# Second attention: q, k and v contracted in three parts of 64 rows, with paired 64-row passes

### What does this kernel compute?

```python
h = h + _L1_attn_ref(_layernorm(h, axis=-1), w_q, w_k, w_v, w_o, b_o)

def _L1_attn_ref(x, w_q, w_k, w_v, w_o, b_o):
    HEADS, DIM_HEAD = (12, 64)
    SCALE = math.sqrt(DIM_HEAD)
    q = _split_heads(x @ w_q)          # x is (images, 36, 192), w_q (192, 768)
    k = _split_heads(x @ w_k)
    v = _split_heads(x @ w_v)
    scores = jnp.einsum('bhnd,bhmd->bhnm', q, k) / SCALE
    attn = jax.nn.softmax(scores, axis=-1)
    h = jnp.einsum('bhnm,bhmd->bhnd', attn, v)
    H = h.transpose(0, 2, 1, 3).reshape(x.shape[0], x.shape[1], HEADS * DIM_HEAD)
    return H @ w_o + b_o
```

### What was edited?

The width of 192 is contracted in three parts of 64 rows. For q and k, two chunks (one of q, one of k) are made together in two banks: a full pass of 128 rows for each, and then two passes of 64 rows, one on the upper and one on the lower half of the rows, next to each other in program order. The same is done for the two halves of the values. The weights are laid out for this by twelve loads in place of one. The four sets of q and k become two pairs, each with one wait ahead of it and one signal behind it that counts two; the loop over tiles is unrolled on TensorE. The scores of two banks, whose heads lie in opposite halves of the rows, alternate between the banks, and the mask comes from a one-hot product over 64 rows. The order of work on ScalarE and VectorE in the attention is the same as before.

```diff
+    def load_attention(eng):
+        q, k, v = 0, INNER[1], 2 * INNER[1]
+        for p, lo, hi, row, c, qk, vs in ((0, 0, KD, 0, 0, q, v), (0, KD, 128, 0, 1, q, v),
...
-    TURN = ((KD, KD), (128, HALF))
+    TURN = ((KD, KD), (128, HALF), (128, HALF), (128, HALF))
...
-            sp.dma_start(araw[1], a1_w).then_inc(s_attw[1], 16)
+            load_attention(sp)
...
                 def project_qk(g, q):
-                    if l == 1 and q < 2:
-                        wait_from(pe, a["ve"], g)
-                    elif l == 1:
-                        pe.wait_ge(a["qkl"], sets * g + q - 1)
                     for j in range(3):
                         n = 3 * q + j
                         for c in range(2):
-                            mm = product(ps[:, 4 + q % 2, j * G:(j + 1) * G],
+                            mm = product(ps[:, 4 + q, j * G:(j + 1) * G],
...
+                def project_pair(g, r):
+                    if r:
+                        pe.wait_ge(a["qkl"], sets * g + 2)
+                    else:
+                        wait_from(pe, a["ve"], g)
+                    right = [x[:, :, bass.ds(g * G, G)] for x in (xh, xl)]
+                    outs = [[ps[:, 4 + u, j * G:(j + 1) * G] for u in range(2)] for j in range(3)]
+                    left = [[w[:, :, (3 * r + j) * 128:(3 * r + j + 1) * 128] for w in (ph, pl)] for j in range(3)]
+                    for j in range(3):
+                        product_pair(outs[j], left[j], right, j == 0)
+                    for j in range(2):
+                        product_halves(outs[j], left[j], right, False)
+                    product_halves(outs[2], left[2], right, True).then_inc(a["qkp"], 2)
+
+                def project_values(g):
+                    pe.wait_ge(a["qkl"], sets * (g + 1))
+                    left = [x[:, :, bass.ds(g * G, G)] for x in (xh, xl)]
+                    right = [m[:, :, QK_COLS:P_COLS] for m in (ph, pl)]
+                    for u in range(2):
+                        for n, (y, z) in enumerate(((0, 0), (0, 1), (1, 0))):
+                            nc.tensor.matmul(ps[:G, 4 + u, 0:V_COLS], left[y][:, u, :], right[z][:, u, :],
+                                             start=n == 0, stop=False, skip_group_check=True)
+                    for n, (y, z) in enumerate(((0, 0), (0, 1), (1, 0))):
+                        for u, rows in ((0, slice(HALF, 128)), (1, slice(0, HALF))):
+                            mm = nc.tensor.matmul(ps[:G, 4 + u, 0:V_COLS], left[y][rows, 1 - u, :], right[z][rows, 2, :],
+                                                  start=False, stop=n == 2, skip_group_check=True)
+                    mm.then_inc(a["vp"], 1)
...
                     else:
+                        halves = [(b, slice(hd * (b % 2), hd * (b % 2 + 1))) for b in banks]
+                        for b, rows in halves:
+                            nc.tensor.matmul(ps[:G, b, 0:w], imageb[rows, :], otherb[rows, :, :], start=True, stop=False,
+                                             skip_group_check=True)
                         for j in range(3):
-                            for b in banks:
-                                head = head_of(l, 3 * b + j)
...
+                            for n, (x, y) in enumerate(((qkh, qkh), (qkh, qkl), (qkl, qkh))):
+                                for b, rows in halves:
...
                     if more:
-                        for q in range(2):
-                            if not first:
-                                pe.wait_ge(a["cte"], 2 * g - 1 + q)
-                            project_qk(g + 1, q)
+                        if not first:
+                            pe.wait_ge(a["cte"], 2 * g)
+                        project_pair(g + 1, 0)
                     if not first:
                         project_out(g - 1)
                     for i in range(ng):
                         turn_probs(g, i)
-                        if more:
-                            project_qk(g + 1, 2 + i)
+                        if more and i == 0:
+                            project_pair(g + 1, 1)
                     for i in range(ng):
                         mix(g, i)
-                        if more and i == 1:
-                            project_v(g + 1)
+                    if more:
+                        project_values(g + 1)
...
-                    with pe.Fori(1, NT - 1) as g:
+                    for g in range(1, NT - 1):
                         body(g, True)
```

More of the change, by code:

```diff
@@ L86 @@
 C_MASK = C_COUNT + 1
-C_ALL = C_MASK + 4 * G
+C_IMAGE = C_MASK + G
+C_OTHER = C_IMAGE + G
+C_ALL = C_OTHER + G
 def shape_constants():
@@ L103, in shape_constants @@
     other = image[:, None] != image[None, :]
-    c[:G, C_MASK:] = np.tile(np.where(other, MASKED, 0.0), (1, 4))
+    c[:G, C_MASK:C_MASK + G] = np.where(other, MASKED, 0.0)
+    for r in range(PER):
+        for row in (r, HALF + r):
+            c[row, C_IMAGE:C_IMAGE + G] = image == r
+            c[row, C_OTHER:C_OTHER + G] = np.where(image == r, 0.0, MASKED)
     return c
@@ L128, in program @@
     identb = sb("identb", [G, G], BF16)
-    maskb = sb("maskb", [G, 4 * G], BF16)
+    maskb = sb("maskb", [G, 4, G], BF16)
+    imageb = sb("imageb", [128, G], BF16)
+    otherb = sb("otherb", [128, 3, G], BF16)
     zero = sb("zero", [128, 6 * D])
@@ L154, in program @@
     shift = sb("shift", [G, NT])
-    W_COLS = (2 * 384 + INNER[0], 3 * INNER[1])
-    ah, al = sb("ah", [128, 2, W_COLS[1]], F16), sb("al", [128, 2, W_COLS[1]], F16)
+    W_COLS = 2 * 384 + INNER[0]
+    QK_COLS, V_COLS = INNER[1], INNER[1] // 2
+    P_COLS = QK_COLS + V_COLS
+    at_hi, at_lo = sb("at_hi", [128, PIECES * P_COLS], F16), sb("at_lo", [128, PIECES * P_COLS], F16)
+    ah, al = (m[:, 0:2 * W_COLS].rearrange("p (c n) -> p c n", c=2) for m in (at_hi, at_lo))
+    ph, pl = (m[:, :].rearrange("p (q n) -> p q n", q=PIECES) for m in (at_hi, at_lo))
     wo = sb("wo", [128, 6, D])
@@ L174, in program @@
     ctxT = work[:, o_ctxT:o_ctxT + 6 * G].rearrange("p (j t) -> p j t", j=6)
-    araw = [work[:, 0:2 * w].rearrange("p (c n) -> p c n", c=2) for w in W_COLS]
+    araw = [work[:, 0:2 * W_COLS].rearrange("p (c n) -> p c n", c=2),
+            work[:, 0:PIECES * P_COLS].rearrange("p (q n) -> p q n", q=PIECES)]
     kdh = big[:, 0:6 * G].bitcast(F16).rearrange("p (c h t) -> p c h t", c=3, h=4)
@@ L318, in load_gate @@
             eng.dma_start(to[split:128, c, :], src[0:128 - split, 1, :]).then_inc(s_gatew, 16)
+    def load_attention(eng):
+        q, k, v = 0, INNER[1], 2 * INNER[1]
+        for p, lo, hi, row, c, qk, vs in ((0, 0, KD, 0, 0, q, v), (0, KD, 128, 0, 1, q, v),
+                                          (1, 0, KD - HALF, HALF, 0, k, v + V_COLS), (1, KD - HALF, 128, 0, 1, k, v + V_COLS),
+                                          (2, 0, HALF, 0, 0, k, v + V_COLS), (2, HALF, 128, KD - HALF, 1, q, v)):
+            eng.dma_start(araw[1][lo:hi, p, 0:QK_COLS], a1_w[row:row + hi - lo, c, qk:qk + QK_COLS]
+                          ).then_inc(s_attw[1], 16)
+            eng.dma_start(araw[1][lo:hi, p, QK_COLS:P_COLS], a1_w[row:row + hi - lo, c, vs:vs + V_COLS]
+                          ).then_inc(s_attw[1], 16)
     def product_pair(outs, left, right, start):
@@ L499, in split_attention @@
             def split_attention(l):
-                pool.wait_ge(s_attw[l], 16)
+                pool.wait_ge(s_attw[l], 16 * (1, 12)[l])
                 if l:
                     pool.wait_ge(A[0]["out"], NT)
-                split(ah[:, :, 0:W_COLS[l]], al[:, :, 0:W_COLS[l]], araw[l], s_att_split)
+                split((ah, ph)[l], (al, pl)[l], araw[l], s_att_split)
             split_attention(0)
@@ L585, in turn @@
                         pe.wait_ge(n_xt, NT * i + t - 3)
-                    w, step = TURN[i % 2]
+                    w, step = TURN[i]
                     for c in range(2):
@@ L612, in project_v @@
                 def project_v(g):
[L613 to L620, removed]
+                    for c in range(2):
+                        mm = product(ps[:G, V_BANK[0], 0:D], [x[:, c, bass.ds(g * G, G)] for x in (xh, xl)],
+                                     [m[:, c, 768:768 + D] for m in (ah, al)], c == 0, c == 1)
@@ L629, in scores @@
                     w = IN_BANK[l] * G
-                    for b in banks:
-                        nc.tensor.matmul(ps[:G, b, 0:w], identb[:, :], maskb[:, 0:w], start=True, stop=False,
+                    if l == 0:
+                        nc.tensor.matmul(ps[:G, i, 0:w], identb[:, :], maskb[:, :, :], start=True, stop=False,
                                          skip_group_check=True)
-                    if l == 0:
                         for n, (x, y) in enumerate(((qkh, kdh), (qkh, kdl), (qkl, kdh))):
@@ L638, in scores @@
                     else:
+                        halves = [(b, slice(hd * (b % 2), hd * (b % 2 + 1))) for b in banks]
+                        for b, rows in halves:
```

(33 more changed lines are left out.)

### What does the profiler show before the change?

How to read it: one execution, slowest core, us unless ns; L and a number is a source line. 1 busy time by engine, 2 the same in 40 slices (tenths; PEclk the granted TensorE clock), 3 DMA queues, 4 the chain that set the end, 5 groups by cost and what they waited for, 6 DMA issues and landing times.

```text
span 996.8 us, 20616 instructions
## 1 busy us (share of the span) xinstructions
PE 767.8 (77%) x7632; PEld 631.6 (63%) x7632; DVE 531.4 (53%) x1148; ACT 337.1 (34%) x664; POOL 156.6 (16%) x140
## 2 busy tenths in 40 slices
PE   4872577788779599999987689999985039999930
PEld 1672466666545488898954468888864028888830
DVE  2537667776552756446324466666655325545412
ACT  1221344444301255445311144444332125554400
POOL 2337000000038600000062000000000530000034
PEclk9986678877599799999999789999985559999975
DMA  6762000000222278777520000000000357878622
GB/s 160 212 224 63 1 2 0 0 0 1 96 75 57 70 216 228 216 220 220 162 61 23 1 1 1 0 0 0 0 1 0 91 145 229 239 228 231 179 66 71
DMA packets 43125, 94.45 MB, mean 95 GB/s; under 512 B 7940, under 2 KB 20372, under 8 KB 42955
## 3 DMA queue, kind: packets, MB, share of 16 engines
q1 hardware_dynamic: 37322, 80.88, 28.8%
q0 software_dynamic: 5760, 13.02, 4.2%
HBM read 80.98 MB, written 12.88 MB: 94 GB/s over the span
## 4 chain that ended last, share of the span: by engine, by line
PE 53%; DVE 21%; issue 8%; DMA 6%; ACT 5%; POOL 4%; SPq 1%; DVEq 0%; ACTq 0%; POOLq 0%
PE ps L845 13%; PE ps L577 8%; PE ps L323 7%; PE ps L332 7%; PE ps L326 6%; PE ps L797 4%; DMA big<-w 3%; DVE mx L1241 2%; DVE work L1248 2%; POOL slots L522 2%; DVE big L1195 2%; POOL big L533 2%; DMA shared<-xcol 2%; PE ps L560 2%; DVE work L1253 2%
## 5 line engine op out<-in xcount | busy, mean ns | idle before, releaser
L845 PE MATMUL ps<-wd,hb 128*96 128x192 f32 (+1 forms) x768 | 131.8, 329 | 0.0
L845 PEld LDWEIGHTS ps<-wd,hb 128*96 128x96 f32 (+1 forms) x768 | 117.5, 156 | 8.8 <-issue 2.4
L1155 DVE SCALAR_TENSOR_TENSOR shared<-wraw,shared 128x768 f16<-128x768 f32 x99 | 105.6, 1069 | 26.7 <-ACT shared L910 24.8
L522 POOL DMA_INDIRECT slots<-xn,slot_i x44 | 43.4, 987 | 455.7 <-DVE slot_i L1403 442.9
L533 POOL DMA_INDIRECT big<-slots,slot_i x44 | 44.0, 1000 | 325.6 <-SPq L454 312.8
L910 ACT ACTIVATE shared<-wraw 128x768 f16<-128x768 f32 x99 | 82.6, 836 | 20.8 <-DMA wraw<-e_wa 20.2
L1479 DVE SCALAR_TENSOR_TENSOR xgl<-ps,xgh 128x384 f16<-128x384 f32 (+1 forms) x32 | 16.8, 524 | 128.6 <-ACT xgh L1034 128.5
L323 PE MATMUL ps<-xgh,shared 128*128 128x192 f16 (+1 forms) x384 | 78.0, 246 | 1.4 <-DVE xgl L1479 1.2
L326 PE MATMUL ps<-xgh,shared 128*128 128x192 f16 (+1 forms) x384 | 77.3, 244 | 0.0
L577 PE MATMUL ps<-xh,ah 128*128 (+1 forms) x396 | 65.0, 219 | 5.0 <-ACT work L941 2.9
L947 ACT ACTIVATE work<-work 108x432 f32<-108x432 f32 (+1 forms) x55 | 34.9, 635 | 92.6 <-DVE work L1248 92.4
(11 more groups left out here) (199 smaller groups left out, 2048.5 us busy)
## 6 DMA issues: line engine op xcount, KB each, us to landing
wraw<-e_wa SPq DMA_DIRECT2D x64, 288.0 KB, 3.4
wd<-e_wd SPq DMA_DIRECT2D x32, 576.0 KB, 4.2
wraw<-e_wa SPq DMA_DIRECT2D x64, 192.0 KB, 3.8
wraw<-e_wa SPq DMA_DIRECT2D x64, 96.0 KB, 3.3
shared<-xcol SPq DMA_DIRECT2D x11, 408.4 KB
slots<-zero POOLq DMA_DIRECT2D x7, 576.0 KB, 4.3
big<-w SPq DMA_DIRECT2D x4, 907.5 KB
work<-a_w SPq DMA_DIRECT2D x1, 2304.0 KB, 8.7
```

Of the source, the lines that this page charges most:

```text
L522: nc.gpsimd.indirect_dma_start(out=slots_dram, out_offset=bass.IndirectOffsetOnAxis(ap=slot_i[:rows, k, t:t + 1], axis=0), in_=xn[:rows, t ...
L845: mm = nc.tensor.matmul(ps[:BT[l], 6 + s, j * D:(j + 1) * D], hb[:, s, o:o + BT[l]], wd[:, s, q, :], start=q == 0, stop=q == HC - 1)
L1155: nc.vector.scalar_tensor_tensor(out=wal[s][:, p, :], in0=wraw[:, p, :], scalar=W_SCALE, in1=wah[s][:, p, :], op0=ALU.mult, op1=ALU.subtra ...
```

### How fast was the old version?

| what | us |
|---|---|
| median of three runs (998.11 to 1000.53) | 999.2 |
| the profiled execution, its own time | 998.67 |
| the profiled execution, its span | 996.8 |
| TensorE busy in the span | 767.8 |
| VectorE busy in the span | 531.4 |
| ScalarE busy in the span | 337.1 |
| eight inner tiles of the second attention, 616.8 to 731.7 | 114.9 |
| TensorE busy in those 114.9 us, at granted clock 1.00 | 109.1 |
| VectorE busy in those 114.9 us | 73.8 |
| ScalarE busy in those 114.9 us | 48.5 |

### Did it help?

The edit cost 0.93% of the run time.

The changed kernel takes 1010.19 us (median of five runs, 1006.96 to 1011.11) against 999.87 us before (five runs, 998.11 to 1001.6): a ratio of 1.0093, with a 95% interval of 1.007 to 1.0117. It is about 10 us slower. The page after says the same: the span is longer (996.8 us before), though TensorE is busy for less time (767.8 us before).

The account below looks back on a forecast made before the run. The prediction took TensorE to pace each tile of the second attention, in a ring with VectorE and ScalarE. Onto the time before it added 12 us for ten tiles and 2 us for clock: 1013 us, 1004 to 1034 (8 in 10).

Parts of the forecast that it names:

- the second pair would wait about 1.8 us: Second attention: TensorE reaches the second pair near 636.7 and idles 1.8 us until the second bank's split at 638.4.
- ScalarE would take the first bank 0.7 us late: Second attention: both banks finish only after 27 slots, so ScalarE takes the first at about 634.2 instead of 633.51.
- The scores were forecast to save perhaps 0.4 us a tile: Second attention, TensorE: scores and mask together save perhaps another 0.4 us of passes a tile.
- The term for the inner tiles: Second attention: the values end near 644.5 instead of 643.31, 1.2 us more for each of ten tiles, 12 us.
- The allowance of 2 us for a lower clock: Second attention: TensorE's gaps may also cost granted clock, as in one stretch of the first attention; 2 us added.
- the forecast's other side: Second pair's wait already met on arrival: 1.8 us gained in each of ten tiles, 981 us; faster was given 0.08.

Follow-up runs that it names:

- the old order: The changed kernel with q and k made again in four single banks at their old places with their old waits; 998.1 us, ratio 0.9993 to the kernel before.

### Why was the prediction nearly right, and which of its terms were not?

The forecast was 1013 us (1004 to 1034), slower by some 13: 1.2 us in each of ten tiles, because TensorE would have to wait for a bank, and 2 us for a lower clock. Measured were 1010.2 us, slower by 10.

The main cause of the loss is the order in which q and k are made, not the passes. The change makes two banks in one group of passes, behind one wait and with one signal. The second pair must wait until VectorE has split the second bank of the first pair, and VectorE comes to that only after the maximum and the subtraction of the second scores. TensorE idles 1.62 us there in every inner tile. Taking both banks ahead of that maximum, with TensorE's instructions untouched, brought the time from 1010.2 us (ratio 1.0093 to the kernel before) to 993.0 us (ratio 0.9945) and the tile from 15.94 to 14.17 us. The order alone, put into the kernel before without any 64-row pass, took 1030.0 us.

- The forecast that the second pair would wait about 1.8 us for the split of the second bank was right: 1.62 us, at the place it named.
- The forecast that ScalarE would take the first bank 0.7 us late was right: it starts 5.21 us after the values end, where it was 4.56.
- The scores were forecast to save perhaps 0.4 us a tile and were rightly left out of the sum: TensorE waited 0.95 us for VectorE's split of the values behind them, where it was 0.25 before.
- The term for the inner tiles was too small: 1.2 us a tile were forecast, 1.57 came (9 tiles, 129.4 to 143.5 us). About 0.25 of the missing 0.37 us lies in the second pair, which took 1.50 us where 27 slots of 0.052, 1.40 us, were assumed (a slot is the distance from the start of one pass, or of one pair of 64-row passes, to the next), and in the values, which took 1.62 instead of 1.47. Most of that is the entry into the 64-row passes, which was not counted: about 0.1 us each time, once in each pair and once in the values. Where the rest arises is not shown. The Trainium skill, "TensorEngine Tiling (Array Packing)", section "Key Properties", says that changing the tiling mode drains TensorE. The 0.14 us between two starts there, against 0.05 elsewhere, agree.
- The allowance of 2 us for a lower clock was too small, and of the tiles only the first lost clock. In the inner tiles the granted clock stayed at 1.00 in spite of 3.9 us of idle time in each. The start of the attention lost 8.0 us, in part by the same waits and in part by the clock. The first values took 3.1 us (577.84 to 580.94) at 0.50 where they took 2.0 us at 1.00 before. In the first tile TensorE idled 3.34 us ahead of the second pair, and the clock stood at 0.50 for the 12 us behind it; the same program in the kernel with the longer split had it at 0.50 for 3.4 us and needed 2.7 us less for that tile. These two already come to 3.8 us. The row of that first pass, then the windows of the first tile after, and then two windows of the same tile before:

```profile
589.66 0.27 PE L347 MATMUL ps<-xh,at_hi 128*128 128x108 f16 x1 [3.34 <-DVE work L1250]
```

```profile
586.00:590.00 4.00, 0.66 (x9) 0.45 (x8) 2.72 (x5) 1.67 (x3) 0.00 (x0) 0.82 0.00 0
590.00:594.00 4.00, 4.00 (x48) 3.67 (x46) 1.03 (x2) 0.77 (x2) 0.00 (x0) 0.50 0.02 4
594.00:598.00 4.00, 3.97 (x36) 3.52 (x36) 1.97 (x4) 0.72 (x2) 0.00 (x0) 0.50 0.00 0
598.00:602.00 4.00, 4.00 (x44) 2.93 (x44) 1.22 (x3) 0.87 (x2) 0.00 (x0) 0.50 0.00 0
```

```profile
590.00:594.00 4.00, 2.36 (x36) 1.84 (x33) 2.30 (x4) 1.57 (x3) 0.00 (x0) 1.00 0.02 4
594.00:598.00 4.00, 3.56 (x57) 3.17 (x58) 2.87 (x5) 2.54 (x6) 0.00 (x0) 1.00 0.00 0
```

That the idle time made the clock fall is not shown. With both banks taken early, no wait of TensorE in that tile was over 0.81 us, and the clock fell all the same, for 3.4 us:

```profile
596.00:598.00 2.00, 2.00 (x22) 1.65 (x22) 1.15 (x3) 0.00 (x0) 0.00 (x0) 0.69 0.00 0
598.00:600.00 2.00, 2.00 (x11) 1.07 (x11) 0.22 (x1) 0.00 (x0) 0.00 (x0) 0.50 0.00 0
```

- A term was left out altogether: GpSimd's split of the weights, 25% narrower, ends 8 us earlier in the first experts, and VectorE's splits behind it took 4.19 instead of 13.67 us. The second attention began 8.0 us sooner in the profiled execution, and 2.6 and 4.0 us sooner in those of two other kernels with the narrow split. With the split made longer again the kernel took 1018.9 us instead of 1010.2. The forecast looked only at the second attention and did not count the splits of its weights at all.

So the mechanism was right, but that the sum came so near was luck: two terms that were short (22 us of loss in the attention up to its last tile, where 12 and 2 were forecast) and one that was missing (8 us of gain) nearly cancelled.

Whether the saved passes are worth having was open in the forecast's other side, 981 us if the wait were already met. With the wait removed the kernel took 993 us, about 5.5 us under the kernel before (ratio 0.9945) and not 18. The shorter split alone is worth more than that, 8.7 us by the medians with and without it in the changed kernel (1018.9 and 1010.2). The inner tile gained only 0.2 us (14.17 against 14.36), and the start of the attention, up to the end of its first tile, still lost 3.7 us. TensorE still idles 2.05 us in such an inner tile, on VectorE and ScalarE: ahead of the turned context (0.94 us), of the first pair (0.57 us) and of the first mix (0.54 us).

What the start of the attention costs in each kernel is not settled. The same TensorE program idled 3.33 us at the same place in the kernel with the longer split, and its first tile took 18.5 us instead of 21.2; no run here isolates what sets the granted clock there.

### What carries over to other kernels?

Making two buffers in one group of passes also joins their waits and signals. Before grouping, write down for each buffer who frees it, and where that stands in the other engine's program order: here the order on VectorE and ScalarE had to change together with TensorE's. Passes saved on TensorE are only worth what is left after the next wait, so read from the trace how long ahead of its use each released buffer was ready. And a smaller tensor changes more places than the one that uses it: look for every engine that touches it, also in stages far ahead.

### What did the runs show of the hardware?

- One VectorE split of two SBUF inputs, 0.96 us as a rule, took 9.65 us while GpSimd worked through 4608 columns of an operation that reads SBUF (9.48 us).
- Two 64-row passes in opposite halves of the rows do run together: 18 of 108 columns were issued from 636.57 to 636.97, 0.05 us from pair to pair, the same as one full pass. Entering them from 128-row passes costs about 0.1 us (0.14 us between two starts in place of 0.05).
- A TensorE that idled 3.34 us was granted 0.50 for the next 12 us in one execution, while gaps of 1.62 us in the inner tiles left it at 1.00. The longest gap alone does not tell: in that first tile the grant also fell to 0.50 with the banks taken early, where no gap was over 0.81 us, and with the old order, where none was over 1.25 us, and it stayed at 1.00 in the kernel before, behind a gap of 1.35 us.
